# Reordered loads, split projection weights and PSUM-summed R and K projections at the head of a decoder layer

**Profiler page.** How to read it: one execution, slowest core, us unless ns; L and a number is a source line. 1 busy time by engine, 2 the same in 40 slices (tenths; PEclk the granted TensorE clock), 3 DMA queues, 4 the chain that set the end, 5 groups by cost and what they waited for, 6 DMA issues and landing times.

```text
span 67.1 us, 1310 instructions; the slowest of 8 cores (65.2 to 67.1 us)
## 1 busy us (share of the span) xinstructions
PE 59.0 (88%) x392; PEld 47.5 (71%) x392; DVE 46.7 (70%) x179; ACT 34.9 (52%) x106; POOL 28.2 (42%) x56
## 2 busy tenths in 40 slices
PE   4999826898749999999999998899999999999950
PEld 1333625583437798887657992899999999999930
DVE  4273068537599999569976466579999995848970
ACT  5200306969276982852599660239542756593300
POOL 3982030000077785918940756000000599987000
PEclk9999999999999999999999999999999999999999
DMA  0886999999996000000000000000000000000002
GB/s 0 260 132 155 238 308 325 291 324 322 341 324 267 38 0 10 0 5 0 0 5 0 0 0 0 10 0 0 0 0 0 0 5 10 0 0 0 0 0 78
DMA packets 2231, 5.78 MB, mean 86 GB/s; under 512 B 272, under 2 KB 912, under 8 KB 2224
## 3 DMA queue, kind: packets, MB, share of 16 engines
q1 hardware_dynamic: 2144, 5.61, 27.8%
q10 hardware_dynamic: 48, 0.08, 0.5%
q0 software_dynamic: 32, 0.00, 0.0%
HBM read 5.56 MB, written 0.13 MB: 85 GB/s over the span
## 4 chain that ended last, share of the span: by engine, by line
PE 72%; DMA 10%; DVE 8%; ACT 2%; issue 1%; SPq 1%; POOL 1%; DVEq 0%
PE ps L1133 12%; DMA xnat<-in_x 10%; PE ps L966 6%; PE ps L1123 5%; PE ps L1122 5%; PE ps L1121 5%; PE ps L1090 5%; PE ps L896 3%; DVE mixed L595 3%; PE ps L1074 3%; PE ps L1082 3%; PE ps L1060 3%; PE ps L930 2%; PE ps L972 2%; PE ps L1048 1%
## 5 line engine op out<-in xcount | busy, mean ns | idle before, releaser
L354 POOL TENSOR_TENSOR wl<-wffn,wh 128x256 fp32r<-128x256 f32 x15 | 10.5, 730 | 13.9 <-DVE r_tw L821 11.0
L1133 PE MATMUL ps<-wffn,aa 128*128 128x128 f32 x72 | 10.5, 276 | 0.0
L511 ACT ACTIVATE sg<-ps 128x256 f32<-128x256 f32 x16 | 5.9, 384 | 7.1 <-PE ps L1123 7.0
L1121 PE MATMUL ps<-xfh,wh 128*128 128x256 f32 x30 | 9.6, 319 | 0.0
L896 PE MATMUL ps<-junk 128*128 128x512 bf16 x25 | 8.7, 513 | 0.9 <-DVE junk L551 0.9
L1133 PEld LDWEIGHTS ps<-wffn,aa 128*128 128x128 f32 x72 | 9.3, 192 | 0.2 <-DVE aa L842 0.2
L1123 PE MATMUL ps<-xfh,wl 128*128 128x256 f32 x30 | 8.5, 285 | 0.0
L1122 PE MATMUL ps<-xfl,wh 128*128 128x256 f32 x30 | 8.5, 283 | 0.0
L842 DVE TENSOR_TENSOR aa<-sg,ps 128x256 f32<-128x256 f32 (+1 forms) x17 | 6.7, 400 | 1.4 <-PE ps L1133 0.7
L896 PEld LDWEIGHTS ps<-junk 128*128 128x128 bf16 x25 | 3.1, 127 | 5.2 <-issue 3.6
L859 DVE SCALAR_TENSOR_TENSOR xtok<-ps,r_tw,xtok 128x128 f32<-128x128 f32 x20 | 6.1, 346 | 0.8 <-PE ps L1133 0.8
(11 more groups left out here) (191 smaller groups left out, 126.2 us busy)
## 6 DMA issues: line engine op xcount, KB each, us to landing
wffn<-in_wffn SPq DMA_DIRECT2D x6, 576.0 KB, 11.8
proj<-in_proj SPq DMA_DIRECT2D x1, 529.0 KB, 8.4
post<-in_post SPq DMA_DIRECT2D x1, 352.0 KB, 9.2
early<-in_early SPq DMA_DIRECT2D x1, 279.5 KB, 3.1
ctxT<-in_ctxT SPq DMA_DIRECT2D x1, 256.0 KB, 9.4
xmix<-in_x_mix SPq DMA_DIRECT2D x1, 192.0 KB, 2.4
ints<-in_ints SPq DMA_DIRECT2D x1, 162.0 KB, 8.8
xnat<-in_x SPq DMA_DIRECT2D x1, 128.0 KB, 6.8
```

The costliest lines, as they stand in the source:

```text
L354: g.tensor_tensor(wl[:, e - WHOLE], wffn[:, e, 0:2 * C], wh[:, e - WHOLE].bitcast(F32), ALU.subtract).then_inc(wl_done, 1)
L511: a.activation(sg[:, e % DEPTH, :], gate, ACT.Silu).then_inc(sg_done, 1)
L1121: t.matmul(dst, hi, xfh[:], start=True, stop=False)
L1133: last = t.matmul(y_at(e, h), aa[:, e % DEPTH, tile(h)], wffn[:, e, 2 * C:3 * C], start=e <= E, stop=e != E)
```

**Starting point.**

- time, median of 3 runs: 68.96 us (68.73 to 71.68)
- time of the profiled execution: 68.83 us
- its span, slowest core (core 3): 67.1 us
- spans of cores 0 to 7: 66.3, 65.2, 65.5, 67.1, 66.0, 66.5, 66.2, 65.5 us
- granted TensorE clock: 0.974 on cores 0, 4, 5 and 6; 1.000 on the others
- PE, DVE, ACT, POOL busy (core 3): 59.0, 46.7, 34.9, 28.2 us
- bytes moved by DMA: 5.78 MB, nearly all in the first 22 us
- chain that ended last: PE 72%, DMA 10%, DVE 8% of the span

**Reference program.**

```python
B, T, C = x.shape                       # 8, 256, 128; x is layer-normed
x_last = concatenate([zeros_like(x[:, :1]), x[:, :-1]], axis=1)
b_a = x_last - x
xx = x + b_a * miu_x
h = tanh(xx @ A).reshape(5, B * T, 32)  # mixes tokens of several batch rows
miu = einsum('smk,skc->smc', h, Bp).reshape(5, B, T, C) + lam
x5 = x[None] + b_a[None] * miu
w_in, k_in, v_in, r_in, g_in = x5
w = td_miu + tanh(w_in @ tdA) @ tdB
k = k_in @ Wk.T * exp(minimum(w, 0.0))
v = v_in @ Wv.T
r = r_in @ Wr.T
g = tanh(g_in @ Wg1) @ Wg2
y = wkv6(r, k, v, w, u)                 # recurrence over tokens
```

**Modification.** The own rows are loaded second, before `early`, from a layout in which each partition reads 1 KB in one piece (before, two of 512 bytes). `proj` is split in two: decay, K and R weights ahead of `ints`, the V and G weights (`gproj`) behind it. `bp` is zeroed by VectorE and not by GpSimd. K and R are summed in PSUM, `W @ xT` first and `W @ mixed` on top, with no `x5` for them. `miu` of G and V, G's `x5` and the third group of tanh come after `kq`, inside the levels; the preparation of V's weights comes ahead of `kq`. The own rows' statistics are taken before the mixing rows are normalized. 12 warm-up matmuls in place of 16, two of them behind the read of `turn`.

```diff
@@ -62,12 +62,12 @@
     return out, at
 
 
-EARLY, NEARLY = _offsets((("ident", P), ("shift", NS * SRC), ("A", NS * LR), ("cols", 11)))
-PROJ, NPROJ = _offsets((("tdA", C), ("tdB", C), ("WkT", C), ("WrT", C), ("WvT", C), ("Wg1", GR), ("Wg2a", C), ("Wg2b", C),
-                        ("hsel", NH)))
+EARLY, NEARLY = _offsets((("ident", P), ("shift", NS * SRC), ("A", NS * LR), ("cols", 12)))
+PROJ, NPROJ = _offsets((("tdA", C), ("WkT", C), ("tdB", C), ("WrT", C)))
+GATE, NGATE = _offsets((("WvT", C), ("Wg1", GR), ("Wg2a", C), ("Wg2b", C), ("hsel", 16)))
 POST, NPOST = _offsets((("WoT", C), ("wq", C), ("wk", C), ("wvT", C), ("pwT", C), ("rT", E), ("tri", NG * NG), ("seg", E),
                         ("bias", E)))
-INTS, NINTS = _offsets((("lvl", MASKED * HD), ("mask", MK)))
+INTS, NINTS = _offsets((("lvl", MASKED * HD), ("mask", 16)))
 COL = {n: i for i, n in enumerate(("miu_x", "lam0", "lam1", "lam2", "lam3", "lam4", "td_miu", "u", "gamma", "beta", "pb"))}
 WCH = 3
 WHOLE = 3
...
@@ -244,9 +247,9 @@
 
 
 
-        MIU = [bank[b][:, 0:S] for b in (0, 1, 7, 5, 0)]
+        MIU = [bank[b][:, 0:S] for b in (0, 1, 7, 5, 7)]
         MIXED = (W_, R_, K_, G_, V_)
-        HB = (7, 4, 2)
+        HB = (7, 2, 5)
         Y = (4, 5)
         OT = ((2, 3), (4, 5))
         FIN = (6, 4)
...
@@ -294,10 +297,11 @@
         @block.sync
         def _(sp):
             sp.dma_start(xmix[:], xmix_d).then_inc(d_xmix, 16)
+            sp.dma_start(xnat[:], x_d).then_inc(d_x, 16)
             sp.dma_start(early[:], early_d).then_inc(d_early, 16)
-            sp.dma_start(xnat[:], x_v).then_inc(d_x, 16)
             sp.dma_start(proj[:], proj_d).then_inc(d_proj, 16)
             sp.dma_start(ints[:], ints_d).then_inc(d_ints, 16)
+            sp.dma_start(gproj[:], gproj_d).then_inc(d_gate, 16)
             sp.dma_start(post[:], post_d).then_inc(d_post, 16)
             sp.dma_start(ctxT[:], ctxT_d).then_inc(d_ctx, 16)
             for k in range(EX // WCH):
...
@@ -314,7 +318,6 @@
             pool.dma_start(turn[:], turn_d).then_inc(d_turn, 16)
             g.memset(neghalf[:], -0.5).then_inc(init_p, 1)
             g.memset(xT[:, 0:1], 0.0).then_inc(init_p, 1)
-            g.memset(bp[:], 0.0).then_inc(init_p, 1)
             g.memset(hT[:], 0.0).then_inc(init_p, 1)
 
             def norm_rstd(n, first, tiles):
...
@@ -323,7 +326,7 @@
                 pool.wait_ge(ln_ve, n + 1)
                 g.tensor_tensor(rstd[:, t], ve[:, t], neghalf[:, t], ALU.pow).then_inc(ln_rstd, 1)
 
-            pool.wait_ge(init_p, 4)
+            pool.wait_ge(init_p, 3)
             norm_rstd(0, LN_MIX, 1)
             norm_rstd(1, LN_MIX + 1, MT - 1)
             norm_rstd(2, LN_OWN, NK)
...
@@ -381,9 +384,9 @@
             a = nc.scalar
             act.preload_act_table(ACT.Exp)
 
+            act.wait_ge(init_bp, 1)
+            act.dma_start(bp[0:LR], bp_d).then_inc(d_bp, 16)
             act.wait_ge(init_p, 3)
-            act.dma_start(bp[0:LR], bp_d).then_inc(d_bp, 16)
-            act.wait_ge(init_p, 4)
             for k in range(MT):
                 act.wait_ge(mix_pe, k + 1)
                 n = len(SLOTS[k]) * ROWS
...
@@ -403,7 +406,6 @@
             tanh_of(1)
             act.wait_ge(w1_pe, 1)
             a.activation(w1[:], bank[3][:, 0:S], ACT.Tanh).then_inc(w1_done, 1)
-            tanh_of(2)
             act.wait_ge(w2_pe, 1)
             a.activation(dec[:], bank[3][:, S:2 * S], ACT.Exp, bias=col["td_miu"]).then_inc(dec_done, 1)
 
...
@@ -413,6 +415,7 @@
                 a.activation(rp[head(n), :, n, :], bank[4][head(n), 0:S].rearrange("p (k t) -> p k t", k=NK), ACT.Copy).then_inc(r_done, 1)
             act.wait_ge(k_done, 1)
             a.activation(kq0[:], kq[:], ACT.Copy).then_inc(kq0_done, 1)
+            tanh_of(2)
             act.wait_ge(d_post, 16)
             a.activation(wqc[:], W["wq"], ACT.Copy, accum_out=wq_mean[:, 0:1]).then_inc(wq_step, 1)
             act.wait_ge(wq_step, 1)
...
@@ -549,6 +552,7 @@
                                     ALU.subtract, ALU.mult).then_inc(ln_xn, 1)
 
             v.memset(junk[:], 0.0).then_inc(junk_done, 1)
+            v.memset(bp[:], 0.0).then_inc(init_bp, 1)
             v.memset(rp[:], 0.0).then_inc(init_v, 1)
             v.memset(at[:], 0.0).then_inc(init_v, 1)
             own = lambda t: xnat[:, t, :]
...
@@ -563,10 +567,14 @@
             for t in range(1, MT):
                 mean_variance(LN_MIX + t)
             with_eps(LN_MIX + 1, MT - 1)
+            dve.wait_ge(d_x, 16)
+            for t in range(NK):
+                row_stats(LN_OWN + t, own(t))
             normed(0, LN_MIX, 1, mix)
+            for t in range(NK):
+                mean_variance(LN_OWN + t)
+            with_eps(LN_OWN, NK)
             normed(1, LN_MIX + 1, MT - 1, lambda t: mix(1 + t))
-            dve.wait_ge(d_x, 16)
-            moments(LN_OWN, NK, own)
 
             def mix_input(k):
 
...
@@ -594,26 +602,25 @@
                 dve.wait_ge(miu_pe, MIXED.index(p) + 1)
                 v.scalar_tensor_tensor(mixed[:, p], MIU[p], col[f"lam{ORDER[p]}"], dx[:], ALU.add, ALU.mult).then_inc(mixed_done, 1)
 
+            def add_own(p):
+                dve.wait_ge(mixed_done, MIXED.index(p) + 1)
+                v.tensor_tensor(x5[:, p], mixed[:, p], xT[:, 1:], ALU.add).then_inc(x5_dve, 1)
+
             mix_in(W_)
-            for p in (R_, K_):
-                mix_in(p)
-                dve.wait_ge(mixed_done, p + 1)
-                v.tensor_tensor(x5[:, p], mixed[:, p], xT[:, 1:], ALU.add).then_inc(x5_dve, 1)
-            mix_in(G_)
-
-            dve.wait_ge(d_proj, 16)
+            mix_in(R_)
+            mix_in(K_)
+
+            dve.wait_ge(d_gate, 16)
             by_head = lambda ap: ap.rearrange("p (n i) -> p n i", n=NH)
             v.tensor_reduce(wv_mean[:, 0, :], by_head(W["WvT"]), X, ALU.add).then_inc(wv_step, 1)
             dve.wait_ge(wv_step, 1)
             v.tensor_scalar(wv_mean[:, 1, :], wv_mean[:, 0, :], 1.0 / HD, None, ALU.mult).then_inc(wv_step, 1)
+            dve.wait_ge(wv_step, 2)
+            v.tensor_tensor(by_head(WvTc[:]), by_head(W["WvT"]), bc(wv_mean[:, 1, :], [C, NH, HD]), ALU.subtract).then_inc(wv_step, 1)
+
             dve.wait_ge(dec_done, 1)
             dve.wait_ge(k_pe, 1)
             v.scalar_tensor_tensor(kq[:], dec[:], 1.0, bank[6][:, 0:S], ALU.min, ALU.mult).then_inc(k_done, 1)
-            dve.wait_ge(wv_step, 2)
-            v.tensor_tensor(by_head(WvTc[:]), by_head(W["WvT"]), bc(wv_mean[:, 1, :], [C, NH, HD]), ALU.subtract).then_inc(wv_step, 1)
-
-            dve.wait_ge(mixed_done, MIXED.index(G_) + 1)
-            v.tensor_tensor(x5[:, G_], mixed[:, G_], xT[:, 1:], ALU.add).then_inc(x5_dve, 1)
 
             def own_products():
 
...
@@ -637,6 +644,9 @@
                 if j == 0:
                     own_products()
                 elif j == 1:
+                    mix_in(G_)
+                elif j == 2:
+                    add_own(G_)
                     mix_in(V_)
                 if j < MASKED:
                     if j > 0:
...
@@ -896,11 +906,12 @@
                     t.matmul(bank[b][:, 0:width], junk[:].to_broadcast([P, P]), junk[:].to_broadcast([P, width]), start=True, stop=True)
 
             pe.wait_ge(junk_done, 1)
-            warm(16, 7)
+            warm(10, 7)
 
             pe.wait_ge(d_turn, 16)
             turn0 = pe.value_load(turn[0:1, 0:1], min_val=0, max_val=NS - 1)
             turns = [(turn0 + s * (B * S % NS)) % NS for s in ORDER]
+            warm(2, 7)
             pe.wait_ge(d_early, 16)
 
 
...
@@ -923,18 +934,21 @@
             for k in range(NK):
                 last = t.transpose(bank[6][:, tile(k)], xn[:, LN_OWN + k, :], ident)
             last.then_inc(own_pe, 1)
+            pe.wait_ge(mixT_done, MT)
             coefficients(1)
             coefficients(2)
 
             def miu(p):
                 t.matmul(MIU[p], bp[:, p, :], hT[:, p, bass.ds(turns[p], S)], start=True, stop=True).then_inc(miu_pe, 1)
 
+            pe.wait_ge(own_done, 1)
+            pe.wait_ge(d_proj, 16)
+            t.matmul(bank[3][:, 0:S], W["tdA"], xT[:, 1:], start=True, stop=False)
             pe.wait_ge(d_bp, 16)
             pe.wait_ge(h_done, 1)
             miu(W_)
-            pe.wait_ge(own_done, 1)
-            pe.wait_ge(d_proj, 16)
-            t.matmul(bank[3][:, 0:S], W["tdA"], xT[:, 1:], start=True, stop=False)
+            t.matmul(bank[6][:, 0:S], W["WkT"], xT[:, 1:], start=True, stop=False)
+            t.matmul(bank[4][:, 0:S], W["WrT"], xT[:, 1:], start=True, stop=False)
             pe.wait_ge(mixed_done, W_ + 1)
             t.matmul(bank[3][:, 0:S], W["tdA"], mixed[:, W_], start=False, stop=True).then_inc(w1_pe, 1)
             pe.wait_ge(h_done, 2)
...
@@ -942,13 +956,10 @@
             miu(K_)
             pe.wait_ge(w1_done, 1)
             t.matmul(bank[3][:, S:2 * S], W["tdB"], w1[:], start=True, stop=True).then_inc(w2_pe, 1)
-            pe.wait_ge(x5_dve, 1)
```

(41 more changed lines are left out.)

**Outcome.** Slower: a run takes 2.7% more time than it did.

The changed kernel took 70.5 us (70.25 to 71.0) against 69.08 us of the kernel before in the same comparison. The medians alone give a ratio of 1.021; the ratio of the undisturbed executions is 1.027, with a 95% interval of 1.019 to 1.035. So the change made the kernel slower, by 2.7%, with 1.9% as the low end.

What follows compares the result with a forecast made beforehand. Up to the levels it saw a chain of short, dependent steps, no single engine bounding; net gains 1.6 us (core 1) and 3.4 (core 3) leave lower-clocked cores slowest near 65.0, plus 1.7 outside the span: 66.7 us, between 65.2 and 68.6.

Steps and rivals of the forecast that it cites:

- Four warm-ups fewer give about 1 us: Head of the kernel: dropping four warm-up matmuls gains about 1 us, half taken back by statistics and partial products put ahead.
- run at half the clock: Strongest not-faster case: some 4 us of matmuls up to `kq` slow, 68.8 us; within 2% had 0.26, slower 0.05.
- the own rows landing near 4 us: Loads at the head: own rows, loaded second in larger pieces, land near 4 us on every core; 8.49 before on core 3.
- the decay's matmul, forecast near 11 us on core 1: Chain ahead of `kq`: the decay's matmul, at 11.52 us on core 1 before, should start near 11.
- The lag of core 3 behind core 1: Up to `kq`: core 3 loses its 1.84 us of lag, as the own rows land early.
- 4.99 us were to become 2.8: Decay's matmul to start of `kq`: about 2.8 us left without two additions, G's product and matmuls, with V's weights ahead.
- The work moved into the levels was to cost 1.1 us: Levels: two products of 0.48 us, one addition and TensorE's wait for a later tanh give back 1.1 us.
- not 2.7 and 4.5: End of `kq`: near 14.2 us, 2.7 us earlier on core 1 and 4.5 on core 3.

**Why the prediction was wrong.**

**The main cause.** The kernel became slower because, with fewer warm-up matmuls, TensorE ran the chain up to `kq` at half its clock on most cores. The prediction took the four warm-ups that were dropped for a gain of about 1 us. They were a loss, and the largest part of the outcome. With 16 warm-up matmuls ahead of the read of `turn` and all else as changed, the kernel took 67.87 us in place of 70.5 (a ratio of 0.975 to the kernel before, interval 0.9625 to 0.988, where the changed kernel had 1.027). The kernel before with 12 in place of 16, two of them behind the read of `turn`, took 70.53 us against 69.51. With the 12 of the changed kernel all ahead of that read it took 70.42 us, so it is their number that counts on the metric, and not that the read stands among them. The first ten warm-ups end by 5.4 us (4.8 to 5.4 on the eight cores), TensorE then stands idle until `turn` has landed, and on six of eight cores its matmuls ran at 1.2 GHz until between 11 and 17 us: on the slowest, pairs of 256-column matmuls took 1.06 us in place of 0.60, and transposes 0.42 in place of 0.27. On the slowest core `kq` started at 19.4 us; with 16 it started there at 15.6.

**The step that failed.** "Four warm-ups fewer give about 1 us" read the chain of core 1, where the 16 warm-ups stood last ahead of the transposes, as if they only held TensorE up. They also raised its clock, and they filled the time until the loads were there. The prediction did name this as the way to the other side, "run at half the clock", but priced it at 68.8 us, 2.1 us above its forecast and no slower than the kernel before, and made it the lesser case. It sized it too low in two ways. On the slowest core the stretch from the first transpose to `kq` took 11.2 us, and with 16 warm-ups 7.8: the clock cost 3.4 us and not 2.1. And it was not one outcome for the chip, but a separate one for each of eight cores, of which the slowest is the metric. With the warm-ups all ahead of the read of `turn`, four cores of eight escaped, and the time was still 70.42 us.

**A landing that was not foreseen.** The prediction had the own rows landing near 4 us; they landed at 3.5 to 5.2. It said nothing of what they displaced. `early`, which the transposes need, moved from second to third place and landed at 7.0 to 8.0 us in place of 4.3 to 5.6. `turn` came about 1 us later, but by another part of the change: the load of `bp` was now issued at 1.6 us in place of 2.7, and with it put back behind the zeroing of `hT` `turn` took 2.6 to 3.5 us in place of 4.4 to 5.3 (and the kernel 70.75 us, as `early` was still late). With 16 warm-ups the transposes therefore started at 6.9 to 8.1 us, later than the 6.4 to 7.2 before, so even with the clock up there was nothing to gain at that point: the decay's matmul, forecast near 11 us on core 1, started at 11.70 there, against 11.52 before. Putting `early` back in second place made the own rows the late load (6.7 to 7.8 us) and did not help: 71.3 us with 12 warm-ups.

**What was right.** These terms can be read once the clock is up, with 16 warm-ups. The lag of core 3 behind core 1, which was to go, fell from 1.84 to 1.0 us (`kq` starts at 15.6 and 14.6 us; before, 18.35 and 16.51), and core 3 no longer stands out from the other cores (15.2 to 15.8). From the start of the decay's matmul to that of `kq`, 4.99 us were to become 2.8; core 1 of the changed kernel shows 2.92 (11.93 to 14.85). This stretch, in which K and R are now summed in PSUM and `kq` comes ahead of G and V, is where the change pays; no run tells its parts apart. The work moved into the levels was to cost 1.1 us, and it cost 1.11 (9.12 us for them against 8.01). Together, with the clock up, `kq` came 1.9 us sooner on core 1 and 2.7 on core 3, not 2.7 and 4.5, and with 1.1 us given back the gain is 0.8 and 1.7 us in the spans (64.4 against 65.2, 65.4 against 67.1).

**Order of size.** The changed kernel's slowest core reached `kq` 3.8 us later than with 16 warm-ups: 3.4 us by long matmuls, and 0.4 because its transposes started later (8.24 against 7.87 us), behind `turn` and two slow warm-ups. `early` late: the transposes start 0.1 to 1.3 us later than in the kernel before, core by core, with the clock up. The levels: 1.1 us. Against these, 2.1 us less from the decay's matmul to `kq` on every core with the clock up, and on core 3 the 1.8 us of waiting for the own rows.

**What to carry to other kernels.**

Warm-up matmuls at the head of a kernel do two things, raise the clock and keep TensorE at work until the first loads are in; count them against the landing of the last load that the first real matmul needs, on the worst core, and not against the chain of one good core. When a load is moved forward, ask which one it displaces: here the third load on the queue was late whichever it was. On many cores a stage with two outcomes is paid at the worse one: in each of the five kernels with 12 warm-ups three to seven of the eight cores had the slow stretch. So compare the cores of one run before looking at the engines of one core.

**What was not expected of the hardware.**

- A granted clock of 1.00 in the records is no proof. Cores 0, 3 and 5 of the changed kernel show 1.00 in every stretch of the head while their transposes took 0.42 us in place of 0.27; on other cores the same state is recorded as 0.50.
- There are two ways into the slow stretch. On cores 0, 3 and 5 of the changed kernel the clock was not up when the warm-ups ended (1.03 us for the last two). On cores 2, 4 and 7 it had risen within the first ten, which ended at 4.8 to 5.1 us, and fell again soon after TensorE took up work behind its wait: on core 7 the two warm-ups behind the hole took 0.60 us, and the transposes 0.42. In the run with `bp` later, core 6 was idle for 1.36 us, had short times at 7.57 us and long ones from 8.8.
- The clock can also rise in a hole: on cores 1 and 6 the first ten warm-ups were all slow, and the two behind an idle time of 1.11 and 1.66 us took 0.60 us.
- So the size of the hole doesn't settle it. With 16 warm-ups and `early` second, core 1 came out of 1.94 us at full speed and kept it. What decides between such cores is not shown here.
- `turn` has 20 bytes and a queue of its own, and took 4.0 to 5.8 us in all runs with `bp` issued at 1.6 us, 2.6 to 3.5 in that with `bp` later. Why the third load on the main queue comes so late in either order is left open: over all runs 128 KB of own rows took 3.7 to 6.8 us from their issue, and 280 KB of `early` 4.9 to 6.4, where as second they took 2.3 to 4.0 and 2.9 to 4.8.
- A loss of 1.0 us in the levels occurs on some cores in most kernels here (cores 0, 4, 5 and 6 of the kernel before: 9.05 us in place of 8.01, mean granted clock 0.974). It is the clock again. The kernel before, first core 0 (a stretch in the levels: its ends and length, PE, PEld, DVE, ACT and POOL busy, granted clock, DMA share, GB/s; and one pair of matmuls), then the same pair on core 3, which has no such loss:

```profile
19.00:21.00 2.00, 2.00 (x10) 1.82 (x9) 1.86 (x6) 2.00 (x8) 1.07 (x4) 0.51 0.98 364
19.42 1.06 PE L979 MATMUL ps<-x,proj 128*128 128x256 f32 x2
...
21.02 0.59 PE L979 MATMUL ps<-x,proj 128*128 128x256 f32 x2
```

  The granted clock of core 0 is 0.51 from 19 to 21 us, and the pair took 1.06 us in place of 0.59. Ahead of it TensorE had waited 0.88 us for `kq` and 0.68 for ScalarE, but core 3 had the same two waits and kept its clock; why some cores fall is not shown.
